# A selective-scan layer with experts: sums, history copies and a D product move off VectorE

## The chip, the cores and the metric

The kernel runs on one core of a Trainium2 chip. The metric is the device time of one launch in microseconds, the median of the runs shown. Lower is better. In the trace PE is TensorE's matmul row, PEld its weight loads, DVE is VectorE, ACT is ScalarE, POOL is GpSimd and SP is SyncE.

## The reference, cut to what matters

The input x is 8 sequences of 2048 rows of 256. It is normalised per row, and two branches are computed from the normalised rows and added to x: a Mamba layer (projection, a causal convolution of 4 taps, a recurrence with 16 states for each of 512 inner columns, a gate) and a mixture of 8 experts, of which each row takes the best two.

```python
u = sum((xp[:, w:w + L, :] * conv_w[:, w] for w in range(d_conv))) + conv_b
u = jax.nn.silu(u)
...
dA = jnp.exp(dt_t[..., None] * A)
hstate = dA * hstate + (dt_t * u_t)[..., None] * B_t[:, None, :]
y_t = jnp.einsum('bdn,bn->bd', hstate, C_t)
...
y = jnp.swapaxes(ys, 0, 1) + u * D
y = y * jax.nn.silu(z)
out = y @ out_proj_w.T
...
gates = jax.nn.softmax(x_flat @ Wg + bg, axis=-1)
topk_gates, topk_idx = jax.lax.top_k(gates, K)
topk_gates = topk_gates / jnp.sum(topk_gates, axis=1, keepdims=True)
expert_out = jnp.einsum('nd,edo->neo', x_flat, We) + be
```

The experts' weighted sum of the two selected rows and the Mamba layer's output are both added to x.

## The kernel before

The rows are cut into 32 chunks of 512 (four blocks t of 128 rows). The 512 inner columns are four tiles k of 128 partitions. Two chunks make one turn of a loop on each engine; the first and the last turn are unrolled.

One chunk is 64 steps, q = 4n + k for state n and tile k. In step q VectorE runs one scan over 512 positions (`scan`, L943: h from the decay dA and the input in PSUM bank ps_x), and adds one block of state n - 1 to y (`add_y`, L955 for state 0, L959 for the others): y is kept with rows in partitions (tile yT), so TensorE first turns h into PSUM bank ps_h. GpSimd scales duT (dt times u, turned) by column n of B (`scale_b`, L591, tile xb, one state ahead, two buffers), and TensorE turns the result into ps_x (`turn_x`, L1120, two banks: step q waits for the scan of q - 2). ScalarE computes dA (`decay`, L749, four buffers).

Around the steps stands other work, put by hand at steps named in the tables Q_... at the head of the file. Each engine runs its part of a step in program order, so an instruction that waits holds all behind it. While the scans of a chunk run, its neighbours are served:

- the front of the next chunk: normalised rows turned (Q_XNT), projection (Q_XC), convolution on GpSimd in steps 10 to 26 with taps from ScalarE (`convolve`), gate logits (Q_LOGIT, Q_LOGIT_TURN), the top-2 chain on VectorE (`top2`, one link a step in steps 16 to 28 and 31 to 36, each link waiting for the one before), the small projections (Q_XD, Q_BC, Q_DT), softplus, dt times u on GpSimd (`times_u`, L556, steps 50 to 56, behind VectorE's max L897), and its turning (Q_DUT, steps 57 to 60). The last three positions of each convolution tile are carried to the next chunk by copies into and out of hist (L889, L892, VectorE, steps 6 to 21).
- the back of the chunk before: y turned back (Q_YG, L1093), u times D (ScalarE, L798) added on VectorE (L909), the gate silu(z) multiplied on GpSimd (`gate_y`, L579), and the output product (Q_OUT).
- the experts of this chunk: 16 jobs (Q_MOE, two steps each: steps 26 to 29 and 36 to 63), each a block t and a pair of experts. TensorE fills one of two PSUM banks ps_s with 512 columns, two experts side by side. Each half must be multiplied by its gate and added to acc: either VectorE does both in one instruction (`experts`, L930), or ScalarE scales it from PSUM into tile scaled (`scale_expert`, L764, two buffers) and GpSimd adds it (`add_expert`, L604). Which job goes which way is said by one line:

```python
MOE_POOL = tuple(i for i in range(1, 16, 2) if 30 <= Q_MOE[i][-1] <= 48 or 57 <= Q_MOE[i][-1] < 62)
MOE_DVE = tuple(i for i in range(16) if i not in MOE_POOL)
```

Here MOE_POOL is jobs 3, 5, 7 and 13; the other twelve are VectorE's, 24 half-tiles in a chunk. By the lists, VectorE's lie in steps 28 to 31 (4), 38 and 39 (2), 42, 43, 46 and 47 (4), and 50 to 63 (14). ScalarE scales one and two steps behind a job's last matmul, GpSimd adds one step later, and what would fall past step 63 is done in step 63:

```python
if q == min(Q_MOE[i][-1] + 1 + j, STEPS - 1):
if q == min(Q_MOE[i][-1] + 2 + j, STEPS - 1):
```

A scaling waits until the previous add from its buffer is done, and a job waits until the job two before it in the banks is taken (`side_taken`). In GpSimd's part of step 63 the last xb for the next chunk (`scale_b(f, 0, 3)`) comes behind the adds.

Of the kernel before, what the change touches and what calls it, by code (L numbers as in the profile page):

```python
# [36 lines left out]
Q_LOGIT_TURN = (14,)  # L37
# [5 lines left out]
MOE_POOL = tuple(i for i in range(1, 16, 2) if 30 <= Q_MOE[i][-1] <= 48 or 57 <= Q_MOE[i][-1] < 62)  # L43
# [16 lines left out]
Q_UD = (41, 42, 43, 45)  # L60
# [59 lines left out]
def apart(eng, passed):  # L120

    eng.nop().then_inc(passed, 1)


def mamba_moe_kernel(nc, x, fc1_w, fc1_b, in_proj_w, conv_w, conv_b, x_proj_w, dt_proj_w, dt_proj_b,
# [21 lines left out]
    with ExitStack() as ctx:  # L147
# [132 lines left out]
        N_LOADS = 15 + KT + TB  # L280
        N_CONSTS = 5 + NE + 1 + 1
# [168 lines left out]
        def _(sp):  # L450
# [19 lines left out]
            for t in range(TB):  # L470
                loads.append((b_gate[:, t, :], bg.rearrange("(a n) -> a n", a=1).to_broadcast((P, NE))))
# [33 lines left out]
        def _(pool):  # L505
# [13 lines left out]
            pool.tensor_scalar(A[:], A[:], -1.0, 1.0, ALU.mult, ALU.mult).then_inc(consts_set, 1)  # L519

# [659 lines left out]
```

## Time and profile before

| what | value |
|---|---|
| median of 3 runs | 4795.73 us (4789.92 to 4801.56) |
| profiled execution, first to last instruction (span) | 4779.7 us; the page gives no other time for it |
| instructions | 86718 |
| matmuls | 24732 |
| VectorE instructions | 6439 |
| ScalarE, GpSimd instructions | 4022, 3986 |

The profile is of one execution. Busy shares are of the span, and an engine's instructions overlap a little, so the sum of their durations is above the busy time. Matmul records are pipelined and their ends are modelled; the starts say more than the durations. The first scan starts at 123.8 us, and from then a chunk takes about 146 us.

### The profile page before, as it was taken

To read this page: it belongs to the slowest core of one execution; us is meant where nothing else is said; L and a number is where in the kernel's file an instruction comes from. 1 tells how busy PE (TensorE), PEld (TensorE's weight loads), DVE (VectorE), ACT (ScalarE), POOL (GpSimd) and SP (SyncE) were. 2 spreads that over 40 slices of the span, in tenths; PEclk is the share of its full clock that TensorE was granted. 3 is DMA by queue.
4 is the path that set the end of the run, shared out by engine and by line. 5 is a ranking of instruction groups with operands and counts; after the bars stand their busy time and mean duration, and the time that the engine had idled before them with its cause. 6 is when DMAs were issued, how large, how long until landed. Compare 5 with 4: busy or idle time off the path is not lost.

```text
span 4779.7 us, 86718 instructions
## 1 busy us (share of the span) xinstructions
PE 4062.4 (85%) x24732; PEld 3124.3 (65%) x24732; DVE 4570.1 (96%) x6439; ACT 2605.7 (55%) x4022; POOL 2753.1 (58%) x3986
## 2 busy tenths in 40 slices
PE   4888888888888888888888888888888888888888
PEld 2566666666666666666666666666666666666666
DVE  2999999999999999999999999999999999999999
ACT  3655555555555555555555555555555555555553
POOL 3556656556556566565665565665655655656643
PEclk7999999999999999999999999999999999999999
DMA  1000000000000000000000000000000000000000
GB/s 46 5 10 6 8 8 10 10 6 10 6 10 10 11 6 7 9 10 10 6 10 6 11 10 10 6 8 8 10 10 6 10 6 10 10 11 6 8 3 10
DMA packets 44207, 44.58 MB, mean 9 GB/s; under 512 B 6969, under 2 KB 43330, under 8 KB 43634
## 3 DMA queue, kind: packets, MB, share of 16 engines
q1 hardware_dynamic: 43634, 37.97, 2.5%
q8 instruction: 233, 3.82, 0.3%
q14 instruction: 340, 2.79, 0.2%
HBM read 21.18 MB, written 16.78 MB: 8 GB/s over the span
## 4 chain that ended last, share of the span: by engine, by line
PE 51%; DVE 26%; issue 18%; DVEq 2%; ACT 2%; POOL 1%; SPq 0%; DMA 0%; ACTq 0%; POOLq 0%
PE ps_s L1016 20%; PE ps_x L1120 12%; PE ps_h L1130 11%; DVE h L943 10%; DVE yT L959 8%; PE ps_f L1016 6%; DVE acc L930 4%; ACT dA L749 1%; DVE wide L909 1%; PE ps_f L1074 1%; DVE yT L955 1%; DVE dt L897 1%; PE ps_s L1093 1%; DVEq L943 0%; DVEq L941 0%
## 5 line engine op out<-in xcount | busy, mean ns | idle before, releaser
L943 DVE TENSOR_TENSOR_SCAN h<-dA,state,ps_x 128x512 f32<-128x512 f32 x2048 | 2598.6, 1269 | 111.5 <-PE ps_x L1120 71.7
L591 POOL TENSOR_SCALAR xb<-duT,bc 128x512 f32<-128x512 f32 x2048 | 1407.7, 693 | 1190.1 <-PE ps_x L1120 1179.6
L749 ACT ACTIVATE dA<-dt,A 128x512 f32<-128x512 f32 x2048 | 1421.5, 714 | 438.7 <-DVE h L943 435.4
L1130 PE MATMUL ps_h<-ident,h 128*128 128x128 f32 x8192 | 1277.3, 279 | 291.2 <-DVE h L943 286.2
L959 DVE SCALAR_TENSOR_TENSOR yT<-ps_h,bc,yT 128x512 f32<-128x512 f32 x1920 | 1387.5, 723 | 0.2
L1120 PE MATMUL ps_x<-ident,xb 128*128 128x128 f32 x8192 | 1266.1, 278 | 94.0 <-DVE h L943 84.3
L1120 PEld LDWEIGHTS ps_x<-ident,xb 128*128 128x128 f32 x8192 | 1012.1, 143 | 413.8 <-DVE h L943 166.0
L1130 PEld LDWEIGHTS ps_h<-ident,h 128*128 128x128 f32 x8192 | 952.1, 143 | 405.7 <-DVE h L943 371.7
L1016 PE MATMUL ps_s<-w_exp,xnT 128*128 128x512 f32 x3072 | 978.0, 426 | 177.9 <-DVE acc L930 134.8
L1016 PEld LDWEIGHTS ps_s<-w_exp,xnT 128*128 128x128 f32 x3072 | 499.5, 189 | 454.8 <-DVE acc L930 186.2
L573 POOL TENSOR_TENSOR u<-u,dt 128x512 f32<-128x512 f32 x384 | 490.0, 1276 | 2.0 <-POOL u L567 0.2
L686 ACT ACTIVATE xc<-ps_f,b_xz 128x512 f32<-128x512 f32 x128 | 88.1, 688 | 425.6 <-PE ps_f L1016 425.5
L930 DVE SCALAR_TENSOR_TENSOR acc<-ps_s,gates,acc 128x256 f32<-128x256 f32 x672 | 314.6, 472 | 1.1
L1016 PE MATMUL ps_s<-xnT,w_xz 128*128 128x512 f32 x768 | 245.2, 427 | 80.4 <-DVE acc L930 80.4
L700 ACT ACTIVATE dt<-xc,cw 128x512 f32<-128x512 f32 x384 | 272.2, 710 | 4.1 <-POOL u L573 3.4
L1016 PE MATMUL ps_s<-w_out,wide 128*128 128x256 f32 x1024 | 272.5, 390 | 0.2 <-DVE wide L909 0.2
L579 POOL TENSOR_TENSOR wide<-wide,sz 128x512 f32<-128x512 f32 x128 | 163.1, 1276 | 181.5 <-DVE wide L909 179.9
L556 POOL TENSOR_TENSOR wide<-dt,u 128x512 f32<-128x512 f32 x128 | 164.6, 1286 | 169.3 <-DVE dt L897 169.3
L611 POOL COPY state<-h 128x4 f32<-128x4 f32 x511 | 96.6, 189 | 285.7 <-DVE h L943 284.3
L777 ACT ACTIVATE sz<-ps_s,b_xz 128x512 f32<-128x512 f32 x128 | 88.1, 688 | 308.1 <-PE ps_s L1016 307.7
L1016 PE MATMUL ps_f<-xnT,w_xz 128*128 128x512 f32 x768 | 247.9, 433 | 1.6 <-DVE xnT L878 1.6
L1016 PEld LDWEIGHTS ps_s<-xnT,w_xz 128*128 128x128 f32 x768 | 124.8, 189 | 142.9 <-DVE acc L930 95.6
(118 smaller groups left out, 3530.9 us busy)
## 6 DMA issues: line engine op xcount, KB each, us to landing
xin<-in_L_attn_x_dram SPq DMA_DIRECT2D x32, 512.0 KB, 3.8
out_dram<-acc SPq DMA_DIRECT2D x128, 128.0 KB, 1.7
xb<-in_L_attn_in_proj_w_dram SPq DMA_DIRECT2D x1, 1024.0 KB
yT<-in_L_ffn_We_dram SPq DMA_DIRECT2D x1, 1024.0 KB
u<-in_L_ffn_We_dram SPq DMA_DIRECT2D x1, 1024.0 KB
xb<-in_L_attn_fc_w_dram SPq DMA_DIRECT2D x2, 256.0 KB
xb<-n_L_attn_out_proj_w_dram SPq DMA_DIRECT2D x1, 512.0 KB
dA<-in_L_attn_x_proj_w_dram SPq DMA_DIRECT2D x1, 96.0 KB
```

The source lines that it names most:

```text
L556: pool.tensor_tensor(wide[:, k, :], dt[:, f.part, k, :], u[:, f.part, k, :], ALU.mult).then_inc(du_ready, 1)
L573: pool.tensor_tensor(u[:, f.part, k, :], u[:, f.part, k, :], dt[:, f.part, i % DT, :], ALU.add).then_inc(conv_chain, 1)
L579: pool.tensor_tensor(wide[:, :, cols], wide[:, :, cols], sz[:, :, cols], ALU.mult).then_inc(yg_ready, 1)
L591: pool.tensor_scalar(xb[:, n % 2, t, :], duT[:, ck.part, t, :], bc[:, ck.part, t, R + n:R + n + 1], 1.0, ALU.mult, ALU.mult).then_inc(xb_r ...
L700: act.activation(dt[:, f.part, i % DT, :], xc[:, k % 2, w:w + CT], ACT.Identity, scale=cw[:, k, w:w + 1]).then_inc(taps_ready, 1)
L749: act.activation(dA[:, k, :], dt[:, ck.part, k, :], ACT.Exp, scale=A[:, k, n:n + 1]).then_inc(dA_ready, 1)
L930: dve.scalar_tensor_tensor(acc[:, t, :], ps_s[side_bank(ck, (MOE, i))][:, j * DM:(j + 1) * DM], gates[:, ck.part, t, e:e + 1], xin[:, ck.p ...
L943: dve.tensor_tensor_scan(h[:, n % 2, k, :], dA[:, k, :], ps_x[q % 2][:], state[:, slot_before(ck), n, k:k + 1], ALU.mult, ALU.add).then_in ...
L959: dve.scalar_tensor_tensor(yT[:, t, :], ps_h[t % 2][:], bc[:, ck.part, t, R + NSTATE + n:R + NSTATE + n + 1], yT[:, t, :], ALU.mult, ALU.a ...
L1016: return pe.matmul(out, lhsT, rhs, start=k == 0, stop=k == n - 1)
L1120: last = pe.transpose(ps_x[q % 2][:, t * P:(t + 1) * P], xb[:, n % 2, t, k * P:(k + 1) * P], ident[:])
L1130: last = pe.transpose(ps_h[t % 2][:, k * P:(k + 1) * P], h[:, n % 2, k, t * P:(t + 1) * P], ident[:])
```

## The change

All 16 expert jobs go by ScalarE and GpSimd. The first y of each block (state 0) is written by ScalarE from PSUM, with the scale C, where VectorE did it. u times D is no longer computed on ScalarE and added on VectorE: TensorE accumulates it onto the turned y in the same PSUM bank, by products with four diagonal tiles d_diag that GpSimd makes once. VectorE then multiplies by silu(z) from PSUM in the same instruction that used to add u times D, and GpSimd's gating products go. The history copies go from VectorE to GpSimd, into the same steps. The top-2 chain is 18 links in place of 19 (the gate bias is added by ScalarE when it copies the logits), two links a step in steps 21 to 26 and 30 to 32, and its tiles are spread over PSUM and SBUF so that no link reads two SBUF tiles. duT has one buffer in place of two.

```diff
-Q_LOGIT_TURN = (14,)
+Q_LOGIT_TURN = (20,)
...
-MOE_POOL = tuple(i for i in range(1, 16, 2) if 30 <= Q_MOE[i][-1] <= 48 or 57 <= Q_MOE[i][-1] < 62)
+MOE_POOL = tuple(range(16))
...
-Q_TOP2 = tuple(range(16, 29))
-Q_E2 = 29
-Q_SHARE = (31, 32, 33, 34, 35, 36)
+N_TOP2, N_SHARE = 12, 6
+Q_TOP2 = tuple((21 + i // 2, i % 2) for i in range(N_TOP2))
+Q_E2 = 28
+Q_SHARE = tuple((30 + i // 2, i % 2) for i in range(N_SHARE))
...
+            for k in range(DT):
+                pool.tensor_scalar(d_diag[:, k, :], ident[:], d_col[:, k:k + 1], 1.0, ALU.mult, ALU.mult).then_inc(consts_set, 1)
...
+            def set_history(f, k):
...
+                pool.tensor_copy(xc[:, k % 2, 0:HIST], hist[:, slot_before(f), k, :]).then_inc(hist_set, 1)
+
+            def save_history(f, k):
+                pool.wait_ge(xc_ready, f.count(DT, k + 1))
+                apart(pool, passed)
+                pool.tensor_copy(hist[:, slot_after(f), k, :], xc[:, k % 2, CT:CT + HIST]).then_inc(hist_saved, 1)
...
-            def gate_y(b, t):
-                pool.wait_ge(yd_ready, b.count(TB, t + 1))
-                pool.wait_ge(sz_ready, b.count(1, 1))
-                cols = slice(t * P, (t + 1) * P)
-                pool.tensor_tensor(wide[:, :, cols], wide[:, :, cols], sz[:, :, cols], ALU.mult).then_inc(yg_ready, 1)
...
-                    act.copy(logitT[:], bank[0:NE, :]).then_inc(logit_ready, 1)
+                    act.activation(logitT[:], bank[0:NE, :], ACT.Identity, bias=b_gate[:, 0:1]).then_inc(logit_ready, 1)
...
-                        if k == 0:
-
-                            wait(act, xb_ready, f.count(NSTATE * TB, -NSTATE * TB))
-                        act.copy(duT[:, f.part, k, :], bank[:]).then_inc(duT_ready, 1)
+                        wait(act, xb_ready, f.count(NSTATE * TB, k + 1 - TB))
+                        act.copy(duT[:, k, :], bank[:]).then_inc(duT_ready, 1)
...
+            def set_y(ck, t):
+
+                act.wait_ge(h_filled, ck.count(STEPS, t + 1))
...
+                wait(act, side_filled, side_count(ck, (YG, t)))
+                act.activation(yT[:, t, :], ps_h[t % 2][:], ACT.Identity,
+                               scale=bc[:, ck.part, t, R + NSTATE:R + NSTATE + 1]).then_inc(y_set, 1)
...
-                        for k in range(DT):
-                            if q == Q_UD[k]:
-
-                                act.wait_ge(du_ready, ck.count(DT, DT))
-                                act.activation(u[:, ck.part, k, :], u[:, ck.part, k, :], ACT.Identity,
-                                               scale=d_col[:, k:k + 1]).then_inc(ud_ready, 1)
...
+                logits, eq, r, share2 = (in_bank(i) for i in range(4))
+                m2, denom, first, second = (col_in_bank(i) for i in range(4))
+                k1, l2, k2, share1 = (gw[:, i, :, :] for i in range(4))
+                m1, best, diff, e2 = (gs[:, i, :] for i in range(4))
...
-                        dve.wait_ge(ud_ready, b.count(DT, DT))
+                        dve.wait_ge(sz_ready, b.count(1, 1))
                         cols = slice(t * P, (t + 1) * P)
                         dve.tensor_tensor(wide[:, :, cols], ps_s[bank][:].rearrange("p (k t) -> p k t", k=DT),
-                                          u[:, b.part, :, cols], ALU.add).then_inc(yd_ready, 1)
+                                          sz[:, :, cols], ALU.mult).then_inc(yg_ready, 1)
...
-                        if has_steps:
+                        if has_steps and q >= 2 * DT:
                             add_y(ck, q // DT - 1, q % DT)
...
                     for i in range(DT):
-                        last = pe.transpose(bank[:, i * P:(i + 1) * P], yT[:, k, i * P:(i + 1) * P], ident[:])
+                        pe.matmul(bank[:, i * P:(i + 1) * P], yT[:, k, i * P:(i + 1) * P], ident[:], start=i == 0,
+                                  stop=False, is_transpose=True, skip_group_check=True)
+                    for i in range(DT):
+                        last = pe.matmul(bank[:, i * P:(i + 1) * P], d_diag[:, i, :], u[:, b.part, i, k * P:(k + 1) * P],
+                                         start=False, stop=i == DT - 1, skip_group_check=True)
```

## Rows read from the trace of the kernel before

**Rows 1.** the page's busy line: busy us, share of span, instructions

```profile
PE 4062.4 (85%) x24732; PEld 3124.3 (65%) x24732; DVE 4570.1 (96%) x6439; ACT 2605.7 (55%) x4022; POOL 2753.1 (58%) x3986
```

**Rows 2.** stretches of one turn: length, busy us (xinstructions) by engine, clock, DMA, GB/s

```profile
1866.35:1888.84 22.49, 17.36 (x109) 13.55 (x110) 22.49 (x29) 9.15 (x15) 10.81 (x14) 0.92 0.00 1
1888.84:1924.72 35.88, 31.90 (x189) 25.00 (x188) 35.13 (x52) 18.44 (x30) 29.25 (x37) 0.95 0.04 13
1924.72:1943.99 19.27, 16.01 (x101) 12.74 (x101) 19.27 (x31) 11.13 (x15) 6.62 (x12) 1.00 0.02 7
1943.99:1955.78 11.79, 11.79 (x63) 7.58 (x62) 10.72 (x16) 8.92 (x11) 3.68 (x8) 1.00 0.01 1
1955.78:1978.20 22.42, 21.82 (x126) 15.63 (x123) 21.92 (x30) 16.36 (x30) 12.54 (x20) 1.00 0.09 25
1978.20:2011.50 33.30, 27.29 (x185) 22.63 (x183) 33.27 (x51) 14.86 (x26) 23.05 (x36) 1.00 0.01 1
2033.98:2068.03 34.05, 30.11 (x189) 23.73 (x188) 33.71 (x53) 18.87 (x31) 29.25 (x37) 1.00 0.04 13
2121.31:2157.62 36.31, 28.31 (x192) 23.22 (x190) 33.34 (x50) 16.60 (x29) 23.03 (x36) 1.00 0.01 3
```

**Rows 3.** timeline of VectorE, two quiet steps

```profile
2013.33 1.27 DVE L943 TENSOR_TENSOR_SCAN h<-dA,state,ps_x 128x512 f32<-128x512 f32 x1
2014.52 0.73 DVE L959 SCALAR_TENSOR_TENSOR yT<-ps_h,bc,yT 128x512 f32<-128x512 f32 x1
2015.16 1.27 DVE L943 TENSOR_TENSOR_SCAN h<-dA,state,ps_x 128x512 f32<-128x512 f32 x1
```

**Rows 4.** costliest-groups view, VectorE lines

```profile
L930 DVE SCALAR_TENSOR_TENSOR acc<-ps_s,gates,acc 128x256 f32<-128x256 f32 x672 | 314.6, 472 | 1.1
...
L955 DVE TENSOR_SCALAR yT<-ps_h,bc 128x512 f32<-128x512 f32 x128 | 92.7, 724 | 0.0
...
L897 DVE TENSOR_TENSOR dt<-dt,wide 128x512 f32<-128x512 f32 x128 | 88.1, 688 | 16.9 <-ACT dt L733 16.9
...
L848 DVE TENSOR_REDUCE gs<-gw 128x4 f32<-128x32 f32 x32 | 5.6, 175 | 0.0
```

**Rows 5.** one stretch, instructions on tile hist alone (VectorE, then GpSimd)

```profile
126.00:4758.00 4632.00, 73.11 (x248) 0.00 (x0) 0.99 0.03 8
```

**Rows 6.** the whole span, instructions on tile gw alone (VectorE)

```profile
0.00:4779.70 4779.70, 166.78 (x480) 0.98 0.03 9
```

**Rows 7.** costliest-groups view, GpSimd and ScalarE lines

```profile
L591 POOL TENSOR_SCALAR xb<-duT,bc 128x512 f32<-128x512 f32 x2048 | 1407.7, 693 | 1190.1 <-PE ps_x L1120 1179.6 <-ACT duT L740 1.3 <-POOL u L573 0.4
...
L556 POOL TENSOR_TENSOR wide<-dt,u 128x512 f32<-128x512 f32 x128 | 164.6, 1286 | 169.3 <-DVE dt L897 169.3
L604 POOL TENSOR_TENSOR acc<-acc,scaled 128x256 f32<-128x256 f32 x224 | 163.3, 729 | 35.7 <-ACT scaled L764 34.6 <-DVE acc L930 0.7
...
L764 ACT ACTIVATE scaled<-ps_s,gates 128x256 f32<-128x256 f32 x256 | 120.4, 470 | 31.4 <-PE ps_s L1016 26.2
...
L611 POOL COPY state<-h 128x4 f32<-128x4 f32 x511 | 96.6, 189 | 285.7 <-DVE h L943 284.3
```

**Rows 8.** last stretch of the first chunk, line 591 alone (GpSimd)

```profile
1978.20:2011.50 33.30, 11.74 (x17) 1.00 0.01 1
```

**Rows 9.** timeline of TensorE, two places

```profile
2045.64 1.03 PE L1016 MATMUL ps_s<-w_out,wide 128*128 128x256 f32 x4
2046.51 0.60 PE L1120 MATMUL ps_x<-ident,xb 128*128 128x128 f32 x4
...
2099.07 0.94 PE L1016 MATMUL ps_s<-w_exp,xnT 128*128 128x512 f32 x3
2099.85 0.60 PE L1120 MATMUL ps_x<-ident,xb 128*128 128x128 f32 x4
2100.29 0.60 PE L1130 MATMUL ps_h<-ident,h 128*128 128x128 f32 x4
```

**Rows 10.** timeline, first scan behind the branch of a turn

```profile
2157.62 1.28 DVE L943 TENSOR_TENSOR_SCAN h<-dA,state,ps_x 128x512 f32<-128x512 f32 x1 [2.93 <-issue]
```

More of the change, by code:

```diff
@@ L361, in mamba_moe_kernel, with y_taken @@
         N_NORM = 4 + TB
-        N_GATE = len(Q_TOP2) + len(Q_SHARE)
+        N_GATE = N_TOP2 + N_SHARE
+        N_SUM = STEPS - TB
+        def y_taken(ck, i):
+            if i < 0:
+                return y_taken(ck.step(-1), i + STEPS)
+            return (y_set, ck.count(TB, i + 1)) if i < TB else (y_added, ck.count(N_SUM, i - TB + 1))
         def side_count(ck, job):
@@ L469, in _ @@
                 loads.append((s_exp[k].rearrange("p (e o) -> p e o", o=DM), We[:, k * P:(k + 1) * P, :].rearrange("e p o -> p e o")))
-            for t in range(TB):
-                loads.append((b_gate[:, t, :], bg.rearrange("(a n) -> a n", a=1).to_broadcast((P, NE))))
+            loads.append((b_gate[:], bg.rearrange("(n a) -> n a", a=1)))
             assert len(loads) == N_LOADS
@@ L632, in steps @@
                     if has_front:
+                        for k in range(DT):
+                            if q == Q_XC[k][0]:
+                                set_history(f, k)
+                            if q == Q_XC[k][-1] + 2:
+                                save_history(f, k)
                         for k in range(DT):
@@ new lines, in top2 @@
+                    lambda: dve.tensor_reduce(m1, logits, AX_X, ALU.max),
+                    lambda: dve.tensor_tensor(eq, logits, over_e(m1), ALU.is_equal),
+                    lambda: dve.tensor_tensor(r, eq, by_index, ALU.mult),
+                    lambda: dve.tensor_reduce(best, r, AX_X, ALU.max),
+                    lambda: dve.tensor_tensor(k1, r, over_e(best), ALU.is_equal),
+                    lambda: dve.scalar_tensor_tensor(l2, k1, -BIG, logits, ALU.mult, ALU.add),
+                    lambda: dve.tensor_reduce(m2, l2, AX_X, ALU.max),
@@ new lines, in top2 @@
+                    lambda: dve.tensor_tensor(eq, l2, over_e(m2), ALU.is_equal),
+                    lambda: dve.tensor_tensor(r, eq, by_index, ALU.mult),
+                    lambda: dve.tensor_reduce(best, r, AX_X, ALU.max),
+                    lambda: dve.tensor_tensor(k2, r, over_e(best), ALU.is_equal),
+                    lambda: dve.tensor_tensor(diff, m2, m1, ALU.subtract),
+                    lambda: dve.tensor_scalar(denom, e2, 1.0, None, ALU.add),
+                    lambda: dve.reciprocal(first, denom),
@@ L867, in top2 @@
+                    lambda: dve.tensor_tensor(second, e2, first, ALU.mult),
+                    lambda: dve.tensor_tensor(share1, k1, over_e(first), ALU.mult),
+                    lambda: dve.tensor_tensor(share2, k2, over_e(second), ALU.mult),
+                    lambda: dve.tensor_tensor(gates[:, f.part, :, 0:NE], share1, share2, ALU.add),
                 )
```

123 lines of the change are left out of this document (49 added, 74 removed).

## The prediction

> **What bounds the kernel now.** The busy line comes first [rows 1]: VectorE is busy for 4570.1 of 4779.7 us (96%), TensorE 85%, GpSimd 58%, ScalarE 55%. The stretch table comes second, because every chunk repeats one pattern of 64 steps [rows 2]: its first six rows are steps 0-9, 10-25, 26-34, 35-39, 40-49 and 50-63 of the first chunk of a turn, the last two are steps 10-25 and 50-63 of the second chunk. In most stretches VectorE is busy to the last tenth of a microsecond. In steps 35-39 it is not: TensorE fills 11.79 of 11.79 us and VectorE idles 1.07. In steps 40-49 TensorE is busy 21.82 of 22.42. In steps 10-25 GpSimd is busy 29.25 of 35.88. So VectorE bounds the sum, and two other engines stand close behind it in some stretches. Last, the timelines give prices. In a quiet step a scan starts 0.64 us behind a y and a y 1.19 behind a scan, though they last 0.73 and 1.27 [rows 3]: an instruction of VectorE costs its duration less some 0.08 us, and the least step is 1.83 us.
>
> **What VectorE sheds, per chunk.** (1) Expert sums: 24 of the 32 half-tiles are VectorE's today, each 0.472 us [rows 4], 0.39 net: 9.4 us. By the step lists they lie 4 in steps 26-34, 2 in 35-39, 4 in 40-49, 14 in 50-63. (2) First y, steps 4-7: four of 0.724 [rows 4], 0.64 net: 2.6. (3) History copies: 73.11 us in 248 [rows 5], 0.29 each; eight at 0.21 net: 1.7. (4) The top-2 chain: the fifteen links that touch gw take 166.78 us in 480 [rows 6], 0.347 each, while a link with one SBUF tile takes 0.175 [rows 4]. With at most one SBUF tile in each link I take 0.175 for all: 15 x 0.17 = 2.6, and with one link fewer, and the few links outside gw, 3.0. Bounds: 0 (the links stay as long) and 15 x 0.26 = 3.9 (each falls to its 0.175 less the 0.08 of overlap). The sum is 16.7 us per chunk. The product with sz replaces the sum with u on VectorE, same shape, at nothing.
>
> The trace shows these links lengthened but not by what. The Trainium skill (GPSIMD Engine Reference, Specifications) says that GpSimd's SBUF interfaces are shared with VectorE, contended by instructions with two SBUF inputs; rows 4 and 6 agree, 0.347 against 0.175, and by it the PSUM links are worth what (4) says.
>
> **What the others take on.** TensorE: four YG jobs gain four 128x128 f32 products each. The nearest row is the output product, two of 256 columns from 2045.64 to 2046.51 [rows 9], 0.43 each; with half the columns 0.22, so 0.87 per job, 3.5 us per chunk in steps 2, 4, 5 and 7. Ends: 0.11 each, as transposes run (0.44 for four [rows 9]), or 0.43: 1.8 to 7. ScalarE: 24 scalings of 0.470 [rows 7] are 11.3 us; four first y of about 0.72 (between one 0.470 of half the width and two of them) replace four D products on it of like size: nothing. GpSimd: 24 adds of 0.729 [rows 7] are 17.5 us, eight copies at 0.189 [rows 7] 1.5, while four gating products leave it. The set-up gains four small diagonal products and loses three loads: nothing, within 5 us.
>
> **Stretch by stretch,** today's mean of the two chunks and what I expect.
>
> Steps 0-9, 22.5: VectorE sheds 2.6 + 0.6, but TensorE's 17.36 grow to 20.8 there, and with VectorE's own 19.3 they do not interleave freely (a transposed x may run two steps ahead, no more). 20.3; gain 2.2.
>
> Steps 10-25, 35.0: VectorE sheds five history copies and most of the chain, 3.4, to 31.6; GpSimd's 29.25 plus five copies is 30.2, just under it. 32.2; gain 2.8.
>
> Steps 26-34, 19.3: four adds and the last links. ScalarE's 11.13 plus four scalings is 13.0 of 17.4, which hides them. Gain 1.9.
>
> Steps 35-39, 11.8: VectorE sheds two adds, but TensorE is the bound and its work is unchanged. Gain 0.
>
> Steps 40-49, 22.4: VectorE falls to 20.8, TensorE keeps 21.8. Gain 0.5.
>
> Steps 50-63, 33.3 and 36.3: VectorE sheds 14 x 0.39 = 5.5, to 27.8. But GpSimd's 23.05, less three xb that belong to the next chunk (17 run, 14 belong [rows 8]), is 21.0, and gains 15 adds x 0.73 = 11.0: 32.0 us in 14 steps, 2.3 a step. It is the new bound. Two things hang on it. The duT transposes wait in TensorE's queue for the fourth dt*u (1.286 us [rows 7]), and between the first and the fourth stand the norm rows, six xb and, new, six adds: so VectorE's earlier max brings the fourth forward by nothing. And the last two MOE jobs put four adds in step 63, ahead of the last xb of the next chunk: after the last matmul come one scaling (0.47), two adds (1.46), the xb (0.69), its transposes (0.44), about 3.1 us in series where VectorE today needs three adds, 1.2. So this stretch stays at 33.3 in the first chunk. In the second the 2.93 us of VectorE's branch [rows 10] partly runs beside GpSimd's tail: 34.5 for 36.3. Mean gain 0.9.
>
> Also uncovered: a scaling waits for the add before it, and the decays (exp for dA) stand behind it on ScalarE; four waits of VectorE's max (two SBUF tiles, 0.688 [rows 4]) for a now busy GpSimd. I take both inside GpSimd's 32 us; from below nothing, from above one add each, 4 x 0.73 = 2.9 us.
>
> The sum is 2.2 + 2.8 + 1.9 + 0 + 0.5 + 0.9 = 8.3 us per chunk, 266 in 32: a span of 4514. The profiled execution's span of 4779.7 lies 16.0 under the median of the runs, 4795.73; with that, **4530 us**. The ends of the d products and the max (3.5 and 2.9 us per chunk more, 1.7 less) move it by about -55 and +200, or not at all where another engine covers them.
>
> **Rivals.** *VectorE's saving in full.* If the queues' lead smooths it all, 16.7 x 32 = 534 us go: 4262. For it: VectorE is the 96% engine, and TensorE's quiet step with a MOE half costs 0.78 + 0.44 + 0.44 = 1.66 [rows 9], under 1.83. Against: steps 35-39 and GpSimd's 32.0. The Trainium skill (Perfetto Trace Analysis, Identifying the Most-Contended Engine) calls matmul busy time a poor measure and takes the weight loads' share instead. By that TensorE has a third to spare, 65% [rows 1], 7.58 of 11.79 in steps 35-39 [rows 2], and this rival would hold. But VectorE waits in just that stretch, so the measurement decides against the rule.
>
> *The bank's way back becomes the bound, slower than now.* Two PSUM banks feed 16 MOE jobs. A bank is free when ScalarE has scaled both halves; a scaling waits for GpSimd's previous add, which stands behind an xb. If each of the 14 jobs from step 36 waits one such pair, 0.69 + 0.73 = 1.42, that is 19.9 us per chunk against 16.7 shed: 102 us slower, 4898. It decides from 1.2 us lost per job. For it: today 4 jobs of 16 go this way, all in stretches where GpSimd has room. The Trainium skill (GPSIMD Engine Reference, Engine selection) puts elementwise work on VectorE, GpSimd being about half as fast with two inputs. The trace agrees, 0.729 for the bare add against 0.472 for product and add; by that rule this case is the likely one. Against: in steps 36-49 GpSimd has the time, 12.54 of 22.42 busy.
>
> *Part of that,* 3.5 to 8 us lost per chunk beyond my sum: 4640 to 4790, up to no change. *The chain not in PSUM:* any link still reading two SBUF tiles would cost 0.17 more, under 6 us in all; it changes nothing.
>
> **Chances.** My forecast with its bounds, 4430 to 4640: 0.60. The full saving, 4260 to 4430: 0.16. Between my forecast and no change: 0.09. No change, within 0.2% (about what a measurement of this kernel can tell): 0.04. Slower: 0.11. So faster is 0.85. The range is 4300 to 4720; it leaves out the best few hundredths, the slow and unchanged cases and some of those just short of them.
>
> **What would show it.** Right: VectorE under 90% busy; GpSimd above 75%, nearly solid in steps 50-63; xb with little idle left there; TensorE waiting for the fourth dt*u; steps 35-39 still 11.8. gw links at 0.17. Wrong: steps 50-63 near 28 us (then 4262 is near), or TensorE waiting on scalings from step 36 on and decays late on ScalarE (then the slow rival).

## The result and the profile after

The changed kernel takes 4645.98 us, the median of 4 runs (4643.32 to 4647.79), against 4793.55 us before; the ratio is 0.9686 with a 95% interval of 0.9672 to 0.97. It is 3.1% faster, where 4530 us were forecast. The page's busy line and four of its groups, to be read against [rows 1, 4, 7]:

```profile
PE 4110.3 (89%) x25756; PEld 3259.2 (70%) x25756; DVE 4108.8 (89%) x5255; ACT 2877.6 (62%) x4790; POOL 3196.3 (69%) x4886
...
L963 DVE TENSOR_TENSOR_SCAN h<-dA,state,ps_x 128x512 f32<-128x512 f32 x2048 | 2606.0, 1274 | 422.3 <-PE ps_x L1138 246.1
L609 POOL TENSOR_SCALAR xb<-duT,bc 128x512 f32<-128x512 f32 x2048 | 1426.3, 700 | 713.0 <-PE ps_x L1138 687.1
...
L791 ACT ACTIVATE scaled<-ps_s,gates 128x256 f32<-128x256 f32 x1024 | 476.5, 469 | 463.2 <-PE ps_s L1030 248.6
L622 POOL TENSOR_TENSOR acc<-acc,scaled 128x256 f32<-128x256 f32 x896 | 668.9, 747 | 133.4 <-ACT scaled L791 123.0
```

VectorE lost 461 us of busy time (4570.1 to 4108.8), but the span lost only 138 (4779.7 to 4641.5). VectorE is no longer full: 89%, and its scan group alone stood idle for 422.3 us. GpSimd went from 58 to 69%, TensorE from 85 to 89%. What was freed beyond the 138 us became waiting of VectorE. The stretches of one chunk show where, the first six rows as in [rows 2], the last row steps 50-63 of the second chunk of the turn:

```profile
1810.11:1832.00 21.89, 19.81 (x161) 17.91 (x159) 19.46 (x22) 13.64 (x23) 9.91 (x21) 1.00 0.01 2
1832.00:1865.05 33.05, 30.38 (x191) 23.90 (x189) 32.46 (x48) 19.19 (x31) 28.99 (x40) 1.00 0.04 13
1865.05:1883.02 17.97, 16.26 (x102) 12.72 (x103) 17.54 (x27) 12.51 (x18) 9.96 (x16) 1.00 0.03 8
1883.02:1895.41 12.39, 12.28 (x64) 8.03 (x65) 9.46 (x11) 8.69 (x11) 4.45 (x8) 1.00 0.01 2
1895.41:1916.74 21.33, 21.02 (x121) 15.17 (x120) 20.49 (x25) 16.29 (x33) 15.33 (x24) 1.00 0.10 26
```

```profile
1916.74:1951.18 34.44, 26.34 (x170) 21.88 (x169) 28.74 (x37) 19.43 (x37) 32.00 (x47) 0.95 0.00 1
```

```profile
2057.86:2093.66 35.80, 27.89 (x171) 23.75 (x170) 28.74 (x36) 19.61 (x37) 31.14 (x45) 0.87 0.01 3
```

Over chunks 2 to 29 (counted from 0) the stretches, from scan start to scan start, have these means in us:

| steps | before | forecast | after |
|---|---|---|---|
| 0-9 | 22.50 | 20.3 | 22.48 |
| 10-25 | 35.17 | 32.2 | 32.78 |
| 26-34 | 19.26 | 17.4 | 17.91 |
| 35-39 | 11.74 | 11.8 | 12.34 |
| 40-49 | 22.37 | 21.9 | 21.20 |
| 50-63 | 34.75 | 33.9 | 34.93 |
| chunk | 145.79 | 137.5 | 141.64 |

Of 8.3 us per chunk forecast, 4.15 came. Steps 0-9 gained nothing, steps 35-39 and 50-63 lost. Steps 35 to 49 together took 33.54 us, where 33.7 were forecast. The waits view names the waits that are new or have grown (columns: engine and line, what it waited for, us in total, times, longest):

```profile
DVE h L963 <- PE ps_x L1138: 246.1, 291, 11.4
...
PE ps_x L1138 <- POOL xb L609: 226.1, 63, 4.4
...
ACT scaled L791 <- POOL acc L622: 210.0, 127, 2.3
...
DVE h L963 <- ACT dA L766: 147.0, 93, 3.0
...
ACT yT L775 <- PE ps_s L1110: 68.0, 31, 2.4
```

TensorE waits 63 times, twice in nearly every chunk, for GpSimd's xb; the scan waits 93 times for a decay on ScalarE; ScalarE's first y waits for the turned y in ps_s, where the D products are. Each has its place. In step 7 (timeline):

```profile
1825.20 1.06 PE L1110 MATMUL ps_s<-u,d_diag 128*128 128x128 f32 x8
...
1826.10 0.60 PE L1138 MATMUL ps_x<-ident,xb 128*128 128x128 f32 x4
1826.30 0.69 ACT L775 ACTIVATE yT<-ps_h,bc 128x512 f32<-128x512 f32 x1 [2.22 <-PE ps_s L1110]
...
1826.88 0.71 ACT L766 ACTIVATE dA<-dt,A 128x512 f32<-128x512 f32 x1
...
1827.73 1.28 DVE L963 TENSOR_TENSOR_SCAN h<-dA,state,ps_x 128x512 f32<-128x512 f32 x1 [2.24 <-ACT dA L766]
```

The fourth first y (L775) may not overwrite yT before TensorE has turned it, which now ends behind eight product records (1.06 us). The decay of step 8 stands behind the first y in ScalarE's program, and the scan of step 8 starts after 2.24 us of idleness. In step 39 the same happens behind the silu of the gate with its two table loads:

```profile
1890.03 1.28 ACT L808 ACT_TABLE_LOAD   x1
...
1891.32 1.91 ACT L808 ACTIVATE sz<-sz 128x2048 f32<-128x2048 f32 x1
...
1893.25 1.28 ACT L680 ACT_TABLE_LOAD   x1
...
1894.55 0.72 ACT L766 ACTIVATE dA<-dt,A 128x512 f32<-128x512 f32 x1
...
1895.41 1.28 DVE L963 TENSOR_TENSOR_SCAN h<-dA,state,ps_x 128x512 f32<-128x512 f32 x1 [1.55 <-ACT dA L766]
```

In step 55 GpSimd is the late one:

```profile
1929.63 1.20 POOL L609 TENSOR_SCALAR xb<-duT,bc 128x512 f32<-128x512 f32 x1
1930.81 0.72 POOL L622 TENSOR_TENSOR acc<-acc,scaled 128x256 f32<-128x256 f32 x1
...
1930.97 1.11 PE L1138 MATMUL ps_x<-ident,xb 128*128 128x128 f32 x4 [4.34 <-POOL xb L609]
...
1931.87 1.06 PE L1148 MATMUL ps_h<-ident,h 128*128 128x128 f32 x4
...
1932.29 1.28 DVE L963 TENSOR_TENSOR_SCAN h<-dA,state,ps_x 128x512 f32<-128x512 f32 x1 [2.01 <-PE ps_x L1138]
```

The xb of 1929.63 took 1.20 us, where xb takes 0.69 in [rows 7]. It ran beside VectorE's max, which began at 1929.61; only when it ended could TensorE turn x, after 4.34 us of idleness. TensorE's next bundles of four took 1.11 and 1.06 us, where [rows 9] shows 0.60. The granted clock says why (stretches: length, busy us of PE, PEld, DVE, ACT, POOL, then the clock):

```profile
1926.00:1930.90 4.90, 0.63 (x3) 0.19 (x1) 4.28 (x6) 1.75 (x4) 4.90 (x7) 1.00 0.00 0
1930.97:1934.00 3.03, 3.03 (x11) 2.65 (x12) 1.71 (x2) 1.62 (x4) 3.03 (x6) 0.50 0.00 0
1934.01:1938.00 3.99, 3.82 (x29) 3.42 (x28) 2.79 (x4) 2.21 (x4) 3.99 (x7) 0.97 0.02 4
```

It stood at 1.00 while TensorE idled, at 0.50, the lower of its two levels (1.2 and 2.4 GHz), in the 3 us behind the wait, and was back at 0.97 in the stretch after. The Trainium skill (TensorE: Matmul & The Clock Gate, Part 1) has the clock fall to half behind idleness; these rows agree. The last wait is that of step 63:

```profile
1947.46 0.84 ACT L791 ACTIVATE scaled<-ps_s,gates 128x256 f32<-128x256 f32 x2 [1.70 <-PE ps_s L1030]
1948.01 0.72 POOL L622 TENSOR_TENSOR acc<-acc,scaled 128x256 f32<-128x256 f32 x1 [1.44 <-ACT scaled L791]
...
1948.89 0.72 POOL L622 TENSOR_TENSOR acc<-acc,scaled 128x256 f32<-128x256 f32 x1 [0.16 <-POOL acc L622]
1949.60 2.02 POOL L609 TENSOR_SCALAR xb<-duT,bc 128x512 f32<-128x512 f32 x3
...
1950.42 0.65 PE L1138 MATMUL ps_x<-ident,xb 128*128 128x128 f32 x4 [2.99 <-POOL xb L609]
...
1951.18 1.28 DVE L963 TENSOR_TENSOR_SCAN h<-dA,state,ps_x 128x512 f32<-128x512 f32 x1 [2.22 <-PE ps_x L1138]
```

Scaling, add, add, xb, transposes stand in series, and the scan of the next chunk starts after 2.22 us of idleness. In some chunks TensorE's clock falls behind this wait too. Steps 0 and 1 of chunk 2 and of chunk 4 (stretches as above; the clock is the number behind the five engines):

```profile
393.75:397.42 3.67, 3.67 (x36) 3.60 (x35) 3.67 (x5) 2.89 (x5) 1.73 (x4) 1.00 0.02 4
677.16:682.51 5.35, 5.35 (x31) 5.06 (x30) 3.85 (x4) 2.42 (x6) 2.82 (x5) 0.59 0.02 5
```

Of chunks 2 to 29, 15 take 3.67 us for these two steps, at a clock of 1.00, and 13 take 4.6 to 5.4 us, at 0.58 to 0.68. In the kernel before none takes over 4. That is 0.6 us per chunk lost in steps 0-9, by the mean. Why the clock falls in some chunks and not in others is not shown.

### The profile page after: what moved, and what is told of

Read it like the earlier page. It is cut to its first block, busy times and chain, and to the rows that moved or that the text cites. A ratio compares the mean times of both kernels' runs of the same rounds, so it can differ in the third digit from the quotient of the medians.

```text
span 4641.5 us, 91115 instructions
## 1 busy us (share of the span) xinstructions
PE 4110.3 (89%) x25756; PEld 3259.2 (70%) x25756; DVE 4108.8 (89%) x5255; ACT 2877.6 (62%) x4790; POOL 3196.3 (69%) x4886
## 4 chain that ended last, share of the span: by engine, by line
PE 51%; DVE 15%; issue 15%; POOL 8%; ACT 6%; DMA 2%; DVEq 1%; SPq 0%; POOLq 0%; ACTq 0%
PE ps_s L1030 14%; PE ps_h L1148 13%; PE ps_x L1138 12%; DVE h L963 8%; PE ps_f L1030 6%; DVE yT L971 5%; POOL acc L622 3%; POOL xb L609 3%; DMA xin<-in_L_attn_x_dram 2%; PE ps_s L1110 2%; ACT dA L766 1%; PE ps_f L1088 1%; ACT sz L808 1%; POOL wide L564 1%; PE ps_s L1107 1%
## 5 line engine op out<-in xcount | busy, mean ns | idle before, releaser
L963 DVE TENSOR_TENSOR_SCAN h<-dA,state,ps_x 128x512 f32<-128x512 f32 x2048 | 2606.0, 1274 | 422.3 <-PE ps_x L1138 246.1
L609 POOL TENSOR_SCALAR xb<-duT,bc 128x512 f32<-128x512 f32 x2048 | 1426.3, 700 | 713.0 <-PE ps_x L1138 687.1
L1138 PE MATMUL ps_x<-ident,xb 128*128 128x128 f32 x8192 | 1278.5, 280 | 246.4 <-POOL xb L609 226.1
L766 ACT ACTIVATE dA<-dt,A 128x512 f32<-128x512 f32 x2048 | 1439.9, 714 | 79.0 <-DVE h L963 49.1
L1148 PEld LDWEIGHTS ps_h<-ident,h 128*128 128x128 f32 x8192 | 965.3, 144 | 279.3 <-issue 211.3
L1030 PE MATMUL ps_s<-w_exp,xnT 128*128 128x512 f32 x3072 | 992.8, 432 | 31.3 <-DVE acc L936 31.3
L791 ACT ACTIVATE scaled<-ps_s,gates 128x256 f32<-128x256 f32 x1024 | 476.5, 469 | 463.2 <-PE ps_s L1030 248.6
L622 POOL TENSOR_TENSOR acc<-acc,scaled 128x256 f32<-128x256 f32 x896 | 668.9, 747 | 133.4 <-ACT scaled L791 123.0
L1030 PEld LDWEIGHTS ps_s<-w_exp,xnT 128*128 128x128 f32 x3072 | 512.9, 194 | 257.5 <-issue 170.8
L775 ACT ACTIVATE yT<-ps_h,bc 128x512 f32<-128x512 f32 x128 | 88.0, 687 | 237.4 <-PE ps_h L1148 169.4
L622 POOL TENSOR_TENSOR acc<-xin,scaled 128x256 f32<-128x256 f32 x128 | 93.8, 733 | 183.7 <-ACT scaled L791 183.5
```

The costliest lines, as they stand in the source:

```text
L609: pool.tensor_scalar(xb[:, n % 2, t, :], duT[:, t, :], bc[:, ck.part, t, R + n:R + n + 1], 1.0, ALU.mult, ALU.mult).then_inc(xb_ready, 1)
L622: pool.tensor_tensor(acc[:, t, :], xin[:, ck.part, t, :] if e == 0 else acc[:, t, :], scaled[:, j, :], ALU.add).then_inc(moe_added_pool, 1)
L766: act.activation(dA[:, k, :], dt[:, ck.part, k, :], ACT.Exp, scale=A[:, k, n:n + 1]).then_inc(dA_ready, 1)
L791: act.activation(scaled[:, j, :], ps_s[side_bank(ck, (MOE, i))][:, j * DM:(j + 1) * DM], ACT.Identity, scale=gates[:, ck.part, t, e:e + 1] ...
L963: dve.tensor_tensor_scan(h[:, n % 2, k, :], dA[:, k, :], ps_x[q % 2][:], state[:, slot_before(ck), n, k:k + 1], ALU.mult, ALU.add).then_in ...
L1030: return pe.matmul(out, lhsT, rhs, start=k == 0, stop=k == n - 1)
```

## The experiments

Times are medians; ratios are to the kernel before on the same chip, which took 4782 to 4784 us there. The changed kernel was not run again beside them: its ratio of 0.9686 is to a kernel before at 4793.55 us, and against 4783 its 4645.98 would be 0.971. So a difference from the changed kernel is given in us, and read best from the steps, since these repeat to some 0.02 us where no wait is near. Steps 0 and 1 are an exception: how many chunks run them at the low clock differs from kernel to kernel.

**One part alone: the sums.** The line that follows was the only edit to the kernel before.

```diff
-MOE_POOL = tuple(i for i in range(1, 16, 2) if 30 <= Q_MOE[i][-1] <= 48 or 57 <= Q_MOE[i][-1] < 62)
+MOE_POOL = tuple(range(16))
```

> The kernel before with one part of the change alone: all 16 expert jobs by ScalarE and GpSimd. Theory A (the sums' gain is eaten in steps 50 to 63 by GpSimd, which there has 32 us of work, and by TensorE in 35 to 49): only the four adds in steps 26 to 34 and some in 40 to 49 are gained, about 2 us per chunk, so 4730, between 4680 and 4790. Theory B (the sums are the whole of the gain, the other parts are neutral): about 4650. Theory C (the sums alone cost time, the other parts carry the gain): above 4800.

Measured: 4785.65 us, ratio 1.0006 (0.9997 to 1.0016): nothing at all. VectorE's busy time fell by 257 us:

```profile
PE 4095.6 (86%) x24732; PEld 3181.1 (66%) x24732; DVE 4313.2 (90%) x5671; ACT 2881.6 (60%) x4790; POOL 3334.2 (70%) x4754
```

Of theory A the loss came out, but not the 2 us per chunk that it left as gain; B and C fell. What VectorE gained in steps 28-31 (1.57 us per chunk) and 40-49 (1.25) went for the most part into step 39 (3.47 for 2.77), into steps 0 and 1 (0.85 more together, at the low clock in 18 of 28 chunks) and into step 32, 3.34 for 1.91, where the scan waits for a decay behind ScalarE's silu (timeline):

```profile
1936.79 1.91 ACT L707 ACTIVATE u<-u 128x2048 f32<-128x2048 f32 x1
...
1938.72 1.28 ACT L661 ACT_TABLE_LOAD   x1
...
1940.61 1.32 ACT L749 ACTIVATE dA<-dt,A 128x512 f32<-128x512 f32 x2
...
1941.46 1.28 DVE L943 TENSOR_TENSOR_SCAN h<-dA,state,ps_x 128x512 f32<-128x512 f32 x1 [1.39 <-ACT dA L749]
```

**All parts but the sums.**

```diff
-MOE_POOL = tuple(range(16))
+MOE_POOL = tuple(i for i in range(1, 16, 2) if 30 <= Q_MOE[i][-1] <= 48 or 57 <= Q_MOE[i][-1] < 62)
```

> The changed kernel with the expert jobs divided as before (jobs 3, 5, 7, 13 by ScalarE and GpSimd, the others on VectorE): the other four parts alone. Theory A: history and chain give 2.4 us per chunk in steps 10 to 25, the first y nothing, so about 4700, between 4670 and 4730. Theory B: about 4790, as before. Theory C: below 4640, faster than the changed kernel.

Measured: 4687.89 us, ratio 0.9804 (0.9788 to 0.982), as theory A said. Steps 10-25 take 32.78 us here and in the changed kernel alike: their gain is that of chain and history copies, not of the sums. A chunk gains 2.84 us here and 4.15 with the sums, so two thirds of the change's gain do not come from its largest part; on top of the others the sums bring 1.31 us per chunk, 42 us in the medians. Steps 39 and 55 take 2.77 and 2.82 us, as before the change, so their longer waits come with the sums. Step 7 takes 3.52 us here too, so its wait does not.

**The chain's tiles in SBUF again**, its links at their new steps.

```diff
-                logits, eq, r, share2 = (in_bank(i) for i in range(4))
-                m2, denom, first, second = (col_in_bank(i) for i in range(4))
+                logits = in_bank(0)
+                eq, r, share2 = (gw[:, 4 + i, :, :] for i in range(3))
+                m2, denom, first, second = (gs[:, 4 + i, :] for i in range(4))
```

> The changed kernel, with the top-2 chain's tiles in SBUF again, but its 18 links at their new steps. Theory A (links that read two SBUF tiles wait until GpSimd's instruction ends): the gw links go from 0.18 back to about 0.35 us where GpSimd works, 1.5 to 2.5 us per chunk more in steps 21 to 32, 4690 to 4725. Rival (the chain costs what its waits from link to link cost, wherever its tiles lie): 4645.

Measured: 4705.17 us, 0.9835 (0.982 to 0.985); theory A. The instructions on gw, first in the changed kernel (8 links a chunk), then here (13 links; span, busy us and count of VectorE):

```profile
0.00:4641.50 4641.50, 47.33 (x256) 0.97 0.03 10
```

```profile
0.00:4707.80 4707.80, 148.74 (x416) 0.96 0.03 10
```

That is 0.185 us for each link against 0.358. The trace here shows where the difference lies. Seven links a chunk read gw and a second SBUF tile. They took 0.18 us where no GpSimd instruction was running when they began (49 of 224), and 0.61 on the mean where one was. Whenever that instruction had more than 0.2 us left, the link ended within 0.06 us of its end (144 of 144). The chain's reductions, which read one tile, took 0.17 to 0.18 us on the mean either way. The Trainium skill (GPSIMD Engine Reference, Specifications) has VectorE's instructions with two SBUF inputs contend with GpSimd; these numbers agree. Links that met one of GpSimd's products or xb cost most: step 24 took 3.4 us in place of 2.3, step 31 2.9 in place of 2.4. Steps 21 to 34 are 2.4 us longer per chunk; the runs show 59 us and not 78, as in the profiled execution only 2 of 28 chunks ran steps 0 and 1 at the low clock.

**The history copies on VectorE again.**

```diff
-                            if q == Q_XC[k][0]:
-                                set_history(f, k)
-                            if q == Q_XC[k][-1] + 2:
-                                save_history(f, k)
...
+                        dve.tensor_copy(xc[:, k % 2, 0:HIST], hist[:, slot_before(f), k, :]).then_inc(hist_set, 1)
...
+                        dve.tensor_copy(hist[:, slot_after(f), k, :], xc[:, k % 2, CT:CT + HIST]).then_inc(hist_saved, 1)
```

> The changed kernel, with the history copies on VectorE again. Theory A (the copies wait on VectorE for a busy GpSimd, 0.29 us each): 0.2 to 0.3 us in each of the steps 6 to 21 that have one, 1.5 to 2.4 us per chunk, 4695 to 4720. Rival (on GpSimd they stand in a nearly full queue, so their place does not matter): 4640 to 4655.

Measured: 4763.34 us, 0.9961 (0.9945 to 0.9976): theory A, and nearly twice its size, 3.65 us per chunk in steps 6 to 21. The copies of three elements take longer beside the fuller GpSimd than they did before ([rows 5] give 0.29 us each):

```profile
0.00:4755.00 4755.00, 136.54 (x256) 0.13 (x1) 0.97 0.03 9
```

0.53 us each. What holds one of them is the GpSimd instruction that runs when it begins (timeline):

```profile
1880.82 1.28 POOL L581 TENSOR_TENSOR u<-u,dt 128x512 f32<-128x512 f32 x1
1880.96 1.16 DVE L903 COPY hist<-xc 128x3 f32<-128x3 f32 x1
```

The copy ends 0.02 us behind it. So do the others: of 143 copies that began with more than 0.2 us of a GpSimd instruction left, 141 ended within 0.06 us of its end, and the 111 that found GpSimd idle took 0.154 us. In the kernel before, too, a copy that found GpSimd idle took 0.154 us. These copies read one SBUF tile, not two. With GpSimd's queue as full as the change makes it, eight copies of three elements on VectorE cost 117 us, more than the 42 that the sums bring.

**The first y on VectorE again.**

```diff
+                if n == 0:
...
+                    dve.tensor_scalar(yT[:, t, :], ps_h[t % 2][:], bc[:, ck.part, t, R + NSTATE:R + NSTATE + 1],
+                                      None, ALU.mult).then_inc(y_set, 1)
+                    return
```

> The changed kernel, with the first y on VectorE again. Theory A (on ScalarE it frees 2.6 us of VectorE and gives as much back by the decay that waits behind it): steps 4 to 8 sum to 11.0 us as they do now, each 1.83 plus its product, 4640 to 4655. Rival (the move is a gain of its own, the wait of step 8 is TensorE's): 2.6 us per chunk lost, 4730.

Measured: 4649.83 us, 0.9721 (0.9706 to 0.9736), the time of the changed kernel. Theory A. Step 7 is 1.83 us here, 3.52 there; steps 4 to 8 sum to 11.0 in both. The move gives VectorE 2.6 us and takes them back in one wait.

**The first y one step later**, so that the decay goes first.

```diff
-                        if DT <= q < DT + TB:
-                            set_y(ck, q - DT)
+                        if DT < q <= DT + TB:
+                            set_y(ck, q - DT - 1)
```

> The changed kernel, with ScalarE's first y put one step later, behind the decay of that step. Theory A (the fourth first y waits for TensorE's last turn of y in step 7, and the decay of step 8 stands behind it, so the scan of step 8 is 1.7 us late): step 7 falls from 3.52 to about 1.9 us, some 50 us in 32 chunks, 4595. Rival (TensorE, with the D products, is the bound in steps 4 to 9, so the wait only changes its name): 4640 to 4650, steps 7 to 9 as long together as now.

Measured: four runs of 4599.76, 4616.59, 4645.73 and 4645.79 us, with mean granted clocks of 0.973, 0.968, 0.958 and 0.958; ratio 0.9695 (0.9664 to 0.9727). The median does not decide. The profiled execution is that of 0.973, and only 3 of its 28 chunks run steps 0 and 1 at the low clock. Such a chunk loses some 0.9 to 1.7 us, so if all 32 did, 29 to 56 us would be lost (an estimate from the step lengths of the changed kernel); the two long runs, of which there is no trace, lie 46 us above the shortest. In the profiled execution step 7 is 2.70 us, not 1.9 and not 3.52, and what the scan waits for has changed its name:

```profile
1816.25 0.60 PE L1138 MATMUL ps_x<-ident,xb 128*128 128x128 f32 x4
...
1817.06 1.28 DVE L963 TENSOR_TENSOR_SCAN h<-dA,state,ps_x 128x512 f32<-128x512 f32 x1 [1.43 <-PE ps_x L1138]
```

So both theories were half right: 0.8 us of step 7 was ScalarE's order, and for the other 0.9 the scan waits on TensorE, whose D products stand ahead of the next turned x. No run has both changes, so what is left of the 0.9 without the products is not shown.

**Without the D products.**

```diff
-                        pe.matmul(bank[:, i * P:(i + 1) * P], yT[:, k, i * P:(i + 1) * P], ident[:], start=i == 0,
-                                  stop=False, is_transpose=True, skip_group_check=True)
-                    for i in range(DT):
-                        last = pe.matmul(bank[:, i * P:(i + 1) * P], d_diag[:, i, :], u[:, b.part, i, k * P:(k + 1) * P],
-                                         start=False, stop=i == DT - 1, skip_group_check=True)
+                        last = pe.transpose(bank[:, i * P:(i + 1) * P], yT[:, k, i * P:(i + 1) * P], ident[:])
```

> The changed kernel without the 16 D products of a chunk; the u*D term is left out of the output. Theory A (the products, 0.9 us in each of four turns of y, stand ahead of the fourth first y and of the next turned x in step 7): step 7 falls from 3.52 to about 2.6, steps 4 to 6 keep what VectorE needs, 0.9 to 1.3 us per chunk, 4605 to 4617. Rival (TensorE has room in steps 2 to 9, the products are hidden): 4640 to 4650.

Measured: 4593.18 us, 0.9604 (0.9589 to 0.9619): theory A, a little more. Step 7 falls to 2.40, which is 1.12 us per chunk, or 36 of the 53 us. Another 0.4 us per chunk lies in steps 0 and 1, where no product stands: 3 of 28 chunks run them at the low clock here, and 13 in the changed kernel. So the products on the path of step 7 cost 0.8 points of this kernel; the rest may be the clock's.

**The decays one step earlier.**

```diff
-                        decay(ck, q)
+                        if q == 0:
+                            decay(ck, q)
+                        if q + 1 < STEPS:
+                            decay(ck, q + 1)
```

> The changed kernel, with every decay one step earlier in ScalarE's program, ahead of the first y, the scalings and the silu of the step before. Theory A (ScalarE's order, not its amount of work, holds the scans of steps 8 and 40): step 7 about 2.7 us as where the first y alone was moved, step 39 from 3.47 to about 2.5, so 1.8 us per chunk, 4590. Rival (steps 35 to 39 are TensorE's, so step 39 only changes what it waits for): the saving is that of step 7 alone, 0.8 us per chunk, 4620.

Measured: 4613.73 us, two runs at 4592 and two at 4635 and 4639 (clocks 0.971 to 0.960), 0.9665 (0.9626 to 0.9704), between the two theories. In the profiled execution (4592.9) steps 7 and 39 are 2.7 and 2.77: ScalarE's order held step 39 too, by the 0.7 us that it had grown. But step 42 grows from 2.4 to 3.0, so the steps 35 to 49 together gain nothing (33.54 to 33.55), as the rival said: there TensorE's work, delayed or not, has to be done. A chunk is 1.72 us shorter, theory A's figure, but not by its sum: 0.8 in step 7, 0.6 in steps 0 and 1, which no chunk runs at the low clock here, and 0.2 in step 32, where a decay was late as well.

**Jobs 8 and 9 back on VectorE.**

```diff
-MOE_POOL = tuple(range(16))
+MOE_POOL = tuple(i for i in range(16) if i not in (8, 9))
```

> The changed kernel, with expert jobs 8 and 9 (the four adds of GpSimd's steps 51 to 54) back on VectorE. Theory A (GpSimd's adds ahead of the last xb of step 55 make TensorE and the scan of step 56 wait 2.7 us, and TensorE's granted clock falls to half behind the wait): GpSimd has 2.9 us less ahead of that xb, VectorE 1.6 more; step 55 falls from 4.5 to about 2.5, steps 56 and 57 by 0.8 together, so about 1.5 us net per chunk, 4595, with a mean granted clock near 0.98. Rival (the scalings' chain from bank to bank holds steps 50 to 60): step 55 stays above 4 us, and the time rises by the 1.6 us of VectorE's adds, 4690.

Measured: 4607.69 us, 0.9632 (0.9619 to 0.9645), clocks 0.977 to 0.980. Theory A. Step 55 is 2.97 us, step 56 1.83, and neither the turning of x for step 56 nor that step's scan waits for xb (timeline, the rows without a bracket):

```profile
1915.21 0.60 PE L1138 MATMUL ps_x<-ident,xb 128*128 128x128 f32 x4
...
1917.50 1.27 DVE L963 TENSOR_TENSOR_SCAN h<-dA,state,ps_x 128x512 f32<-128x512 f32 x1
```

Steps 55 to 57 take 6.77 us where they took 9.81, and their clock is 1.00. A part of this is lost again: 21 of 28 chunks run steps 0 and 1 at a lower clock here, 13 in the changed kernel.

**Jobs 14 and 15 back on VectorE**, the tail only: `MOE_POOL = tuple(range(14))`.

> The changed kernel, with expert jobs 14 and 15 (the four adds of steps 62 and 63) back on VectorE. Theory A (the series scaling, add, add, xb, transposes behind the last matmul sets the end of step 63): step 63 falls from 4.2 to about 3.1 us in the first chunk of a turn, while in the second VectorE's branch of 2.9 us stands alone again: 0 to 30 us less, 4615 to 4646. Rival (GpSimd's sum of work sets steps 50 to 63): four adds less, 2.9 us per chunk, 4555.

Measured: 4648.87 us, 0.9723 (0.9707 to 0.9739): no gain, 3 us above theory A's upper end, and far from the rival. Step 63 falls from 4.16 to 3.14 in the first chunk and rises from 4.60 to 6.03 in the second, where VectorE's branch is bare again. Four adds less at the end leave step 55 as it was (4.38 for 4.47) and save nothing, so the sum of GpSimd's work over steps 50-63 is not what decides; it is what stands ahead of two xb.

**The last xb ahead of the last adds.**

```diff
+                    if has_front and 0 <= q - Q_XB0 < TB:
+                        scale_b(f, 0, q - Q_XB0)
+                    if has_steps:
                         add_expert(ck, q)
...
-                        if 0 <= q - Q_XB0 < TB:
-                            scale_b(f, 0, q - Q_XB0)
```

> The changed kernel, with GpSimd's xb of steps 60 to 63 (for state 0 of the next chunk) put ahead of the adds of the same step. Theory A (the four adds of step 63 stand ahead of the xb that the next chunk's first scan needs): step 63 falls from 4.2 and 4.6 to about 2 us in the first chunk of a turn, less in the second, where VectorE's branch takes 2.9 anyway: 1.2 us per chunk, 4605. Rival (GpSimd must do this work all the same, so the wait moves into steps 0 and 1): the sum of steps 63, 0 and 1 stays at 8.3 us, 4640 to 4650.

Measured: 4587.3 us, 0.9592 (0.9578 to 0.9607). Theory A and a little more: step 63 is 1.91 us in the first chunk, 4.29 in the second, 1.28 less on the mean, and steps 0 and 1 take 1.84 and 1.83 us, with no chunk over 4 us, 0.57 less. No work was moved to another engine.

**Three moves at once:** the decays, jobs 8 and 9, the last xb.

> The changed kernel with three moves at once: the decays one step earlier, expert jobs 8 and 9 on VectorE, the xb of steps 60 to 63 ahead of the adds. Theory A (three separate waits, steps 7 and 39, step 55, step 63): the savings add, 1.7 + 1.3 + 1.8 us per chunk, 4490. Rival (the second and third remove the same lateness of GpSimd): 4530 or more, and step 55 or 63 keeps a part of its wait.

Measured: 4509.86 us (4500.28 to 4512.38), ratio 0.9427 (0.9414 to 0.944), the fastest kernel here, 2.9% below the changed one. The savings nearly add: a chunk takes 137.2 us, 4.4 less; theory A's sum was 4.8. Its busy line, and steps 50-63:

```profile
PE 4041.0 (90%) x25756; PEld 3209.3 (71%) x25756; DVE 4153.9 (92%) x5383; ACT 2837.5 (63%) x4662; POOL 3082.5 (69%) x4758
```

```profile
1860.75:1891.38 30.63, 25.17 (x172) 21.05 (x171) 30.24 (x41) 16.85 (x33) 26.80 (x41) 1.00 0.00 1
```

VectorE is busy 30.24 of 30.63 us there, GpSimd 26.80, and the clock is 1.00; in the waits view TensorE's matmul row waits for xb twice, for 1.8 us together, where it was 226.1.

## Why the prediction was right and where it was not

Its sign held, and so did its mechanism that VectorE's shed work is worth what the other engines let through. Its size did not: 148 us came of 265 forecast, in the medians. The measured 4646 us lie just above the 4430 to 4640 that were given a chance of 0.60, in a stretch that was given 0.09. (That band is narrower above than the forecast's own bounds of -55 and +200, which reach to 4730.) It is also where the rival *part of that* has its time, but by other causes than the rival names. The three moves give 274 us, so the saving was to be had; the order of three queues, and four adds too many on one of them, kept half of it.

- *VectorE's part, 16.7 us per chunk.* Busy time fell by 461 us, 14.4 per chunk. The links came at 0.185 for the 0.175 taken. Of the missing 2.3 us, 0.9 is work that stayed and got longer: the scans, the y and above all the max, which takes 0.793 us for 0.688. The rest was not traced. (By its own numbers the chain's upper bound, 15 x 0.26, should be 15 x 0.25; nothing hangs on it.) The gain in steps 10-25 came as 2.4 for 2.8, in 26-34 as 1.35 for 1.9 (two dependent links in a step cost 0.4 to 0.5 us together, not two net prices, and step 32 has 0.2 us of a late decay), in 40-49 as 1.2 for 0.5.
- *Steps 0-9: this is the largest miss,* 2.2 us forecast, none found. The price of the D products was right (0.87 us per job; eight records from 1825.20 and the next turn at 1826.10 show 0.90), and they were said to interleave badly. What the step left out is that the four first y were put on ScalarE "at nothing", as replacing four D products of like size: by amount of work that is so, but the fourth waits for TensorE's last turn of y, and the prediction did not name who stands behind it. The decay of step 8 does. VectorE's saving came, steps 4 to 6 are 1.9 us shorter, and step 7 gave it back. By the run with the later first y, of the 1.7 us that step 7 grew 0.8 are ScalarE's order and 0.9 a wait on TensorE. Another 0.6 went in steps 0 and 1, at the low clock behind the wait of step 63.
- *Steps 35-39, 0 forecast, 0.6 lost.* TensorE's bound was right; the scalings ahead of ScalarE's silu pushed a decay behind it (without them step 39 is 2.77 us, with them 3.47). With steps 40-49 the sum was right, 33.54 for 33.7: what was lost here came back there. The sentence on decays behind scalings was there, but was priced only inside steps 50-63.
- *Steps 50-63.* GpSimd's work was forecast at 32.0 us and measured at 32.00 and 31.14; but the stretch took 34.6 and 35.3, where 33.3 and 34.5 were forecast: full or not, it is late where someone waits for it. The tail in step 63 is as written: 2.22 us of wait, from the chain that was listed, 0.47 + 1.46 + 0.69 + 0.44. What was expected to hold TensorE, the fourth dt*u, was not the first: the last xb of state 14 came late before it, in step 55. The clock at half behind that wait was not foreseen. On the mean the stretch lost 0.2 where 0.9 was to be gained.
- *The 16 us between span and run* are not a property of a run. Here every execution lies 1.8 us above its span (4643.32 to 4641.5); by that the profiled execution of before took some 4781.5 us (an estimate) and lay below the runs that stood beside it. On spans the forecast was 4514, the result 4641.5.
- *The rivals.* VectorE's saving in full did not come. TensorE's two banks did not become the bound, and their way back got quicker. In the kernel before, TensorE waited for VectorE's sums to take a bank (waits view):

```profile
PE ps_s L1016 <- DVE acc L930: 215.2, 254, 1.8
```

In the changed kernel no row has TensorE waiting for a scaling. ScalarE's own waits for adds, 210.0 us, are there; what they cost by themselves is not shown. The sums alone, on the kernel before, came out as no change.
- *What was to be seen.* VectorE under 90%, GpSimd nearly solid in steps 50-63, links at 0.17: yes. GpSimd above 75%: no, 69%, as it idles elsewhere. TensorE waiting for the fourth dt*u: it waited for xb. Steps 35-39 at 11.8: 12.3. Late decays on ScalarE, named as a sign of the slow rival: yes, 147.0 us, without that rival's other sign.

## What to carry to other kernels

Work moved off the fullest engine is worth what the queues that take it can do in order, not what they can do in sum: ask for each moved instruction what it waits for and what stands behind it, and put the instruction that another engine's next step needs ahead of those that nothing waits for. Here moving one call ahead of another in GpSimd's program was worth 59 us, and all the expert sums 42 on top of the other parts. A copy of three elements cost 1.16 us where it met a long instruction of GpSimd: ask what runs there when it begins. And a share of work that an engine has room for over a chunk may still be late at the two places where someone waits for it.

## What was not expected of the hardware

- TensorE's granted clock falls behind an idle stretch of its own: 4.34 us without work, then 0.50 for 3.03 us. In steps 55 to 57 its mean is 1.00 in the four kernels where TensorE does not wait for xb in step 55 (before, all but the sums, jobs 8 and 9 back, three moves), and 0.67 to 0.75 in the ten others. In steps 0 and 1 the changed kernel runs some chunks at 1.00 and some at 0.58 to 0.68, and the kernel with the later first y ran in 4600 us at a mean clock of 0.973 and in 4646 at 0.958. What decides between these is not shown.
- A small VectorE link on two SBUF tiles, or a copy of three elements within SBUF, that begins while a GpSimd instruction runs ends when that one has ended: 144 of 144 links on gw and a second tile, and 141 of 143 copies, where more than 0.2 us of it was left.
- The max and GpSimd hold each other up. In the changed kernel the max took 0.676 us where no GpSimd instruction was running when it began (32 of 128) and 0.832 on the mean where one was. GpSimd's power instruction (4 elements, L539) took 1.03 us in the one case without a max beside it and 1.47 to 1.49 in the 31 with one; in the kernel before, 31 without took 1.01 to 1.03. An xb takes at most 0.72 us without a max beside it, and up to 1.21 with one.
